# The 64-channel remainders of two token tiles in the two row halves of TensorE: gate product and attention values of a vision tower

## The chip, the cores and the metric

The kernel runs on one core of one Trainium2 chip. The metric is the device time of one launch in microseconds, the median of several runs. Everything is fp32.

## The reference

The 32 images of 3x96x96 are cut into 36 patches each, so there are 1152 tokens of 192 channels, which go through three stages:

```python
h = patches @ W.T + b
# stage 1, with its own layer norm ahead of it
x = x + sigmoid(r) * bi_wkv(decay, first, k, v) @ Wo.T     # k, v, r = ln1(x) @ Wk.T, Wv.T, Wr.T
n = ln2(x)
x = x + sigmoid(n @ Wr_f.T) * (square(relu(n @ Wk_f.T)) @ Wv_f.T)   # the feed-forward with its gate product
# stage 2, with its own layer norm ahead of it
q, k, v = ln(x) @ qkv_w.T + qkv_b       # 12 heads of 16 channels, 36 tokens of an image attend to each other
x = x + softmax(q k / 4) v @ proj_w.T + proj_b
x = x + mixture of 8 experts, the best 2 of each token
```

The change touches two of these products, the gate product `n @ Wr_f.T` and the values `ln(x) @ qkv_w[v].T`, each 1152 x 192 by 192 x 192.

## The kernel before, in words

The 1152 tokens are nine tiles of 128 tokens. For the feed-forward (kind "2") and the attention (kind "b") the tiles stand in four batches: tiles 0 and 1, 2 and 3, 4 and 5, and 6, 7 and 8. The normalised tokens are turned by TensorE (step `turn`), and ScalarE writes them to `HT`, channels on partitions: `HT[:, 0]` has channels 0 to 127, `HT[0:64, 1]` channels 128 to 191. For the kinds "2" and "b" ScalarE writes the last 64 channels a second time to `HT[64:128, 1]` (L794, behind L791 for the first two writes), because the products `kf` (first feed-forward layer) and `qk` (queries and keys) read them there.

A product over 192 channels is two matmuls into one bank. `over_channels` (L1389 and L1390) does both on the whole array of 128 rows, the second with weights whose lower 64 rows are zero. `side_by_side` (L1395 and L1398) takes two products with the same tokens: first the two matmuls over 128 channels (L1395), then the two over 64 channels (L1398), one in rows 0 to 63 of the array and one in rows 64 to 127, into different banks. Each fp32 matmul is two LDWEIGHTS and two MATMUL rows in the profile, so a "x4" is two matmuls.

All engines walk one written list of steps, `ORDER`, each doing its part of every step in that order and waiting on semaphores. `jobs_of` turns the list into a list of PSUM jobs, which go round the eight banks; a product starts when the bank's job of eight places earlier is freed. The steps that matter here are, for a batch or tile number g:

- `kf:0:g`, `kf:1:g`, `kf:2:g`: first layer for a batch, two of six blocks each. ScalarE squares the result (L869, L872).
- `rv:t`: for one tile, the gate product (`over_channels`, L1389 and L1390 on `rvw`), then six matmuls of the second layer (L1505), into one bank. Ahead of the first L1505 of a batch TensorE waits for the last square of the batch. Then ScalarE takes the tanh of the gate (L880) and VectorE multiplies (L1156).
- `ff:g`: VectorE adds the batch to the residual; then `stats:b`, `apply:b`, `turn:b` normalise it for the attention.
- `qk:g`: queries and keys of eight images, with a last product by `over_channels`; ScalarE writes queries (L885, L887) and then in `spread` the keys four times (L901).
- `vt:g`: for each tile of a batch, the values by `over_channels` (L1389 and L1390 on `qkvw`); ScalarE copies them (L909), SyncE stores them to DRAM and loads them back another way (`vl`).
- `sc`, `s`, `exp`, `pt`, `pv`, `ot`, `proj`: scores, softmax and the rest of the attention.

At the place that the change touches in the list the steps stand as `rv:4 apply:2:3 qk:0 spread:0:0 spread:1:0 turn:2:3 vt:1 rv:5 ff:2 kf:0:3`.

Of the kernel before, what the change touches and what calls it, by code (L numbers as in the profile page):

```python
# [18 lines left out]
B, NT, C = 32, 36, 192  # L19
# [31 lines left out]
def tiles_of(kind, g):  # L51

    return range(BATCH[kind][g], BATCH[kind][g + 1])
# [82 lines left out]
sub:1:1 wexp:1:0 wexp:1:1 kvr:1:2 wkv:1:3 sub:1:2 sub:1:3 wexp:1:2 wexp:1:3 wexp:1:4 apply:2:0 turn:2:0 wkv:1:4  # L136
wkv:1:5 kvr:2:2 wexp:1:5 kf:0:0 stats:2:1 apply:2:1 kf:1:0 kf:2:0 wkv:1:6 rc:1 wkv:1:7 turn:2:1 rv:0 rv:1 ff:0
stats:b:0 kf:0:1 kf:1:1 kf:2:1 wo:2 hx:2 apply:b:0 wo:3 hx:3 turn:b:0 stats:2:2 apply:2:2 rv:2 rv:3 turn:2:2 vt:0
kf:0:2 kf:1:2 kf:2:2 ff:1 stats:b:1 apply:b:1 stats:2:3 turn:b:1 rv:4 apply:2:3 qk:0 spread:0:0 spread:1:0 turn:2:3
vt:1 rv:5 ff:2 kf:0:3 kf:1:3 stats:b:2 apply:b:2 kf:2:3 sc:0:0 sc:1:0 s:0 vl:0:0 vl:1:0 s:1 s:2 exp:0 exp:1 exp:2 s:3  # L140
vm:0:0 vm:1:0 exp:3 s:4 exp:4 s:5 exp:5 rv:6 turn:b:2 rv:7 rv:8 pt:0 pt:1 ff:3 stats:b:3 apply:b:3 qk:1 pv:0
spread:0:1 spread:1:1 pv:1 vt:2 pt:2 turn:b:3 sc:0:1 s:6 exp:6 s:7 sc:1:1 exp:7 s:8 s:9 s:10 pt:3 vl:0:1 s:11 vm:0:1
qk:2 spread:0:2 spread:1:2 vt:3 exp:8 exp:9 exp:10 exp:11 ot:0 pv:2 ot:1 pv:3 sc:0:2 vl:1:1 s:12 s:13 pt:4 pt:5 s:14
# [13 lines left out]


FILL = "kvr:0:0=4 kvr:0:1=3 logits:2=3 turn:g:3=5 logits:3=3 rank=6 list=14 xt:0=11 xt:1=3"


def fillers():
# [65 lines left out]
def build(nc, xp, chan, const, tokw, tokb, kvrw, wow, kfw, rfw, vfw, qkvw, projw, projb, gatew,  # L228
# [13 lines left out]
    with ctx:  # L242
# [289 lines left out]
        def _(sp):  # L532
            def load(name, dst, src):
                sp.dma_start(dst, src).then_inc(loaded[name], 16)
# [19 lines left out]
            load("wow", WOWODD[C1:128, :], wow[C1:128, 1, :])  # L554
            load("kfw", KFW, kfw)
            load("rfw", RFW[:, 0, :], rfw[:, 0, :])
            load("rfw", RFW[0:C1, 1, :], rfw[0:C1, 1, :])
            load("vfw", VFW, vfw)
            for b in range(2):
                rows = 128 if b == 0 else C1  # L560
                thirds = qkvw[0:rows, b, :].rearrange("p (w c) -> p w c", w=3)
                load("qkvw", QKVW[0:rows, b, 0:256].rearrange("p (w c) -> p w c", w=2), thirds[:, 0:2, 0:128])
                load("qkvw", QKVW[0:rows, b, 256:384].rearrange("p (w c) -> p w c", w=2), thirds[:, 0:2, 128:C])
                load("qkvw", QKVW[0:rows, b, 384:], thirds[:, 2, :])
            load("qkvw", QKVW[C1:128, 1, 128:256], qkvw[C1:128, 1, C:C + 128])
            load("projw", PROJW[:, 0, :], projw[:, 0, :])
            load("projw", PROJW[0:C1, 1, :], projw[0:C1, 1, :])
# [83 lines left out]
        def _(pool):  # L651
# [9 lines left out]
            pool.sem_inc(cleared, 1)  # L661
            ch.then(pool.memset(HT[C1:128, 1, :], 0.0))
            ch.then(pool.memset(QKVW[C1:128, 1, 0:128], 0.0))
            ch.then(pool.memset(QKVW[C1:128, 1, 256:], 0.0))
            ch.then(pool.memset(WOW[C1:128, 1, :], 0.0))
            ch.then(pool.memset(OT1[C1:128, :], 0.0))
            ch.then(pool.memset(QT[C1:128, :, 1, 0:GT], 0.0))
            ch.settle()
            ch.step(pool.memset(WOWODD[0:C1, :], 0.0))
            pool.sem_inc(weights_cleared, 1)  # L670
            ch.then(pool.memset(RFW[C1:128, 1, :], 0.0))
            ch.then(pool.memset(GATEW[C1:128, 1, :], 0.0))
            ch.step(pool.memset(OT1[C1:C1 + 1, :], 1.0))
            pool.sem_inc(weights_cleared, 1)
# [694 lines left out]
        def _(pe):  # L1369
# [3 lines left out]
            def begin(job):  # L1373
                b, n = PLACE[job]
                if n:
                    pe.wait_ge(bank_free[b], n)
                return banks[:, b, :]

            def end(ins, job):
                ins.then_inc(bank_full[PLACE[job][0]], 1)  # L1380
# [6 lines left out]
            def over_channels(dst, moving, stationary):  # L1387

                mm(dst, stationary[0], moving[0], start=True, stop=False)  # L1389
                return mm(dst, stationary[1], moving[1], start=False, stop=True)  # L1390

            def side_by_side(dst, moving, stationary, jobs):
# [3 lines left out]
                for i, (ps, st, job) in enumerate(zip(dst, stationary, jobs)):  # L1396
                    r = slice(C1 * i, C1 * (i + 1))
                    end(mm(ps, st[1][r], moving[1][r], start=False, stop=True), job)  # L1398

            def w_(wt, lo, hi):  # L1400
                return wt[:, 0, lo:hi], wt[:, 1, lo:hi]

            def h_(lo, hi):
                return HT[:, 0, lo:hi], HT[:, 1, lo:hi]
# [6 lines left out]
                    mm(ps[:, 0:C], ident, CO[:, 0:C], start=True, stop=True)  # L1411

            seen = set()

            def need(*ns):
                for n in ns:
# [4 lines left out]
            for step in STEPS:  # L1421
# [73 lines left out]
                elif kind == "rv":  # L1495
# [1 line left out]
                    gg = batch_of("2", t)  # L1497
                    i = t - BATCH["2"][gg]
                    nth = ffs(STEPS, gg)[1] if ffs(STEPS, gg) else 0
                    ps = begin(("rv", t))  # L1500
                    over_channels(ps[0:T, 0:C], w_(RFW, 0, C), h_(T * t, T * (t + 1)))
                    if i == 0:
                        pe.wait_ge(kf_ready, HB * (nth + 1))
                    for m in range(HB):
# [31 lines left out]
                elif kind == "vt":  # L1536
                    need("qkvw")
                    turned_(pe, "b", g)
                    for t in tiles_of("b", g):
                        ps = begin(("vt", t))  # L1540
                        end(over_channels(ps[0:T, 0:C], w_(QKVW, 2 * C, 3 * C), h_(T * t, T * (t + 1))), ("vt", t))
                elif kind == "pt":
                    p = g
                    ps = begin(("pt", p))
                    keep_busy(ps, *step)
                    gg, q = divmod(p, GI // 2)
                    pe.wait_ge(p_ready, NR * (gg + 1))
                    for s in range(NS):
                        ins = pe.transpose(ps[0:108, 128 * s:128 * (s + 1)], SS[gg % 2][:, q, 108 * s:108 * (s + 1)], ident)  # L1549
                    end(ins, ("pt", p))  # L1550
                elif kind == "pv":
                    p = g
                    ps = begin(("pv", p))
                    keep_busy(ps, *step)
                    taken(pe, ("pt", p))
                    gg, q = divmod(p, GI // 2)
                    pe.wait_ge(v_masked[2 * gg + q // 2], HS)

                    for s in range(NS):
                        for a in range(2):  # L1560
                            ins = mm(ps[64 * a:64 * a + 64, SW * s:SW * (s + 1)], PT[:, p % 2, 128 * s + 64 * a:128 * s + 64 * a + 64],  # L1561
                                     VS[:, 2 * q + a, SW * s:SW * (s + 1)], start=True, stop=True)
                    end(ins, ("pv", p))
                elif kind == "ot":
                    p = g
                    ps = begin(("ot", p))
                    keep_busy(ps, *step)
                    taken(pe, ("pv", p))
                    pe.transpose(ps[:, 0:128], O[:, p % 2, 0:128], ident)
                    end(pe.transpose(ps[0:C1, 128:256], O[:, p % 2, 128:C], ident), ("ot", p))  # L1570
                elif kind == "proj":
                    need("projw")
                    for i, t in enumerate(tiles_of("g", g)):
                        ps = begin(("proj", t))
                        if i == 0:
                            keep_busy(ps, *step)
                        for p in range(T * t // (2 * NT), (T * t + T - 1) // (2 * NT) + 1):
                            taken(pe, ("ot", p))
                        end(over_channels(ps[0:T, 0:C], w_(PROJW, 0, C), [o[:, T * t:T * (t + 1)] for o in OT]), ("proj", t))
                elif kind == "logits":  # L1580
                    need("gatew")
                    ps = begin(("lg", g))
                    keep_busy(ps, *step)
                    turned_(pe, "g", g)
                    for i, t in enumerate(tiles_of("g", g)):
                        ins = over_channels(ps[0:T, E * i:E * (i + 1)], w_(GATEW, 0, E), h_(T * t, T * (t + 1)))
                    end(ins, ("lg", g))
# [186 lines left out]
```

## Time and profile before

| what | value |
|---|---|
| timed runs | 339.0, 341.5 and 342.07 us, median 341.5 us |
| span of the profiled execution, first to last instruction | 338.8 us |
| TensorE busy | 304.0 us, 90% of the span |
| VectorE, ScalarE, GpSimd busy | 59%, 55%, 24% of the span |
| mean granted TensorE clock | 0.973 |

The profiled execution has its span alone on record. The run of 339.0 us is the timed one that stands nearest to it, 0.2 us above; that much lies around the span.

### The profile page before, as it was taken

How to read it: one execution, taken by the hardware profiler on the slowest of the kernel's cores; microseconds unless marked ns; L12 is line 12 of the kernel's file. 1: busy time of each engine (PE TensorE's matmuls, PEld its weight loads, DVE VectorE, ACT ScalarE, POOL GpSimd, SP SyncE). 2: the span in 40 equal slices, each digit the busy share in tenths (PEclk: the TensorE clock that was granted, in tenths of full speed). 3: DMA queues.
4: the chain of work that ended last, by engine and by line, in shares of the span. 5: the costliest groups of instructions: out<-in, count | busy, mean ns of one | idle time of the engine just before them, and what ended most of it. 6: DMA issues, size and time to landing. Idle time of an engine off the chain costs nothing.

```text
span 338.8 us, 7332 instructions
## 1 busy us (share of the span) xinstructions
PE 304.0 (90%) x2495; PEld 257.4 (76%) x2495; DVE 198.4 (59%) x529; ACT 187.2 (55%) x491; POOL 82.6 (24%) x88
## 2 busy tenths in 40 slices
PE   8997996689698999999988999999999999999940
PEld 5985784467467696859766788798999999999930
DVE  0734998797997663145666888876244444444240
ACT  1044444924669647668778997224655555555420
POOL 9710002000000102010100001113345666666332
PEclk9999999959979999999999999999999999999995
DMA  7990000000000069169713343223123333333222
GB/s 218 359 319 10 0 3 0 1 0 2 0 0 0 0 216 333 38 175 291 231 45 82 86 116 126 80 61 103 46 41 56 57 56 57 51 53 52 28 28 23
DMA packets 24112, 29.18 MB, mean 86 GB/s; under 512 B 6138, under 2 KB 19818, under 8 KB 24074
## 3 DMA queue, kind: packets, MB, share of 16 engines
q1 hardware_dynamic: 20186, 23.87, 23.5%
q0 software_dynamic: 3888, 4.81, 9.1%
q8 instruction: 23, 0.38, 0.5%
q14 instruction: 15, 0.12, 0.1%
HBM read 23.56 MB, written 5.11 MB: 85 GB/s over the span
## 4 chain that ended last, share of the span: by engine, by line
PE 52%; DVE 14%; DMA 10%; ACT 9%; issue 7%; SPq 3%; POOL 2%; POOLq 1%; DVEq 0%; ACTq 0%
PE banks L1666 7%; DMA out<-ffn 6%; PE banks L1637 6%; PE banks L1505 5%; PE banks L1389 5%; PE banks L1395 4%; PE banks L1390 4%; PE banks L1646 3%; PE banks L1398 2%; ACT patch L901 2%; PE banks L1472 2%; DMA patch<-in_xp 2%; PE banks L1473 2%; PE banks L1549 1%; PE banks L1561 1%
## 5 line engine op out<-in xcount | busy, mean ns | idle before, releaser
L689 POOL TENSOR_TENSOR rs<-va,consts 128x4 f32<-128x4 f32 (+3 forms) x16 | 14.6, 914 | 187.3 <-DVE va L1040 99.3
L972 ACT ACTIVATE ffn<-banks,ffn 128x128 f32<-128x128 f32 x120 | 33.1, 376 | 29.8 <-PE banks L1646 24.4
L721 POOL DMA_INDIRECT out<-ffn x20 | 32.4, 1622 | 37.0 <-DMA out<-ffn 27.5
L1666 PE MATMUL banks<-arena,ffn 128*128 x240 | 41.1, 327 | 0.0
L1666 PEld LDWEIGHTS banks<-arena,ffn 128*128 128x128 f32 x240 | 38.7, 190 | 0.3 <-issue 0.2
L711 POOL DMA_INDIRECT vs<-xh_scratch,ffn x21 | 21.2, 1010 | 18.6 <-issue 8.2
L791 ACT ACTIVATE ht<-banks,chans 128x256 f32<-128x256 f32 (+3 forms) x32 | 16.9, 584 | 10.1 <-PE banks L1445 9.8
L1505 PE MATMUL banks<-rvw,ffn 128*128 128x192 f32 x108 | 19.2, 328 | 1.1 <-ACT ffn L872 1.1
L1338 DVE TENSOR_SCALAR kvrw<-patch,ffn 128x192 f32 x20 | 6.6, 329 | 22.8 <-issue 13.3
L1430 PEld LDWEIGHTS banks<-arena,patch 128*128 128x128 f32 x108 | 17.8, 190 | 1.9 <-issue 1.0
L1430 PE MATMUL banks<-arena,patch 128*128 128x192 f32 x108 | 19.0, 329 | 0.2
L1505 PEld LDWEIGHTS banks<-rvw,ffn 128*128 128x128 f32 x108 | 17.7, 190 | 1.7 <-ACT ffn L872 1.7
L1411 PE MATMUL banks<-consts 128*128 128x192 f32 x104 | 18.8, 330 | 0.0
L1445 PE MATMUL banks<-consts,xh 128*128 128x128 f32 (+1 forms) x72 | 10.9, 278 | 8.0 <-ACT xh L775 7.3
L962 ACT ACTIVATE ffn<-banks,chans 128x128 f32<-128x128 f32 x21 | 9.6, 458 | 13.8 <-PE banks L1625 13.6
L1472 PE MATMUL banks<-arena,consts 128*128 128x288 f32 x48 | 15.6, 407 | 1.6 <-issue 1.6
L1411 PEld LDWEIGHTS banks<-consts 128*128 128x128 f32 x104 | 16.7, 190 | 0.1
L1389 PE MATMUL banks<-ht,kvrw 128*128 128x288 f32 x40 | 14.8, 455 | 1.4 <-ACT ht L791 1.4
L1445 PEld LDWEIGHTS banks<-consts,xh 128*128 128x128 f32 (+1 forms) x72 | 7.6, 126 | 11.1 <-issue 9.7
L1637 PE MATMUL banks<-ffn,rvw 128*128 128x128 f32 x120 | 15.9, 282 | 0.0
L1395 PE MATMUL banks<-ht,ffn 128*128 128x256 f32 (+1 forms) x48 | 15.3, 442 | 0.6 <-issue 0.5
L1473 PE MATMUL banks<-arena,minus 128*128 128x288 f32 x48 | 15.5, 405 | 0.0
(233 smaller groups left out, 701.3 us busy)
## 6 DMA issues: line engine op xcount, KB each, us to landing
arena<-in_w SPq DMA_DIRECT2D x8, 576.0 KB, 7.6
patch<-in_xp SPq DMA_DIRECT2D x8, 384.0 KB, 6.2
arena<-in_w1a SPq DMA_DIRECT2D x8, 384.0 KB, 7.0
vs<-v_scratch SPq DMA_DIRECT2D x24, 114.8 KB
arena<-in_w1b SPq DMA_DIRECT2D x16, 96.0 KB, 5.8
out<-h SPq DMA_DIRECT2D x1, 864.0 KB
ffn<-in_kfw SPq DMA_DIRECT2D x1, 768.0 KB, 7.8
patch<-in_b SPq DMA_DIRECT2D x1, 768.0 KB, 4.5
```

Source lines behind the costliest of these rows:

```text
L711: pool.indirect_dma_start(XG[j % 3], None, xh_dram[:, :], bass.IndirectOffsetOnAxis(ap=IG[:, j:j + 1], axis=0)).then_inc(gathered[j % 3], 16)
L721: pool.indirect_dma_start(out[:, :], bass.IndirectOffsetOnAxis(ap=IS[:, j:j + 1], axis=0), YG[j % 2], None, compute_op=ALU.add).then_inc(s ...
L972: ins = A(HST[j % 2][:, 128 * m:128 * (m + 1)], ps[:, 128 * (m % 3):128 * (m % 3 + 1)], ACT.Gelu, bias=BIAS[j % 4][:, m:m + 1])
L1389: mm(dst, stationary[0], moving[0], start=True, stop=False)
L1395: mm(ps, st[0], moving[0], start=True, stop=False)
L1411: mm(ps[:, 0:C], ident, CO[:, 0:C], start=True, stop=True)
L1430: ins = mm(ps[0:T, 0:C], XP[:, g, k, :], tw[:, k, :], start=(k == 0), stop=(k == KP - 1 and g not in TOK_BY_ACT))
L1472: mm(ps, ident, plus[:, images, :], start=True, stop=False)
L1473: end(mm(ps, MINUS[:, :], here(m)[:, images, :], start=False, stop=True), job)
L1505: ins = mm(ps[0:T, C:2 * C], KF[:, m, T * i:T * (i + 1)], VFW[:, m, :], start=(m == 0), stop=(m == HB - 1))
L1637: ins = mm(ps[m // 3][:, 128 * (m % 3):128 * (m % 3 + 1)], we[:, 128 * m:128 * (m + 1)], xt[:, 0, :], start=first and m % 3 == 0, stop=not ...
L1666: ins = mm(ps[:, 0:C], HST[j % 2][:, 128 * k:128 * (k + 1)], W2[:, bass.ds(e, 1), C * k:C * (k + 1)], start=(k == 0), stop=(k == HB - 1))
```

## The change

`rv` and `vt` no longer do a tile alone. `twins` cuts a batch into pairs, and where the batch has three tiles the first one stands alone: 0 and 1, 2 and 3, 4 and 5, 6, 7 and 8. A new helper, `stand_together`, does the matmuls over 128 channels of both tiles in the whole array, and then the two over 64 channels in the row halves, one tile in rows 0 to 63 and the other in rows 64 to 127. The tokens are the stationary operand, the weights (192 columns) the moving one, as before. For a tile that stands alone the second matmul has 64 rows, not 128. In `rv` the gate products of both tiles now stand ahead of both tiles' L1505, and both banks are taken ahead of them.

The weights must then stand in both halves, so the loads of `RFW` and of the value part of `QKVW` bring 128 rows, not 64, and the zeroing of these rows by GpSimd is left out. In `ORDER` the step `rv:5` goes from behind `vt:1` to behind `rv:4`; nothing else in the list changes.

```diff
-... rv:4 apply:2:3 qk:0 spread:0:0 spread:1:0 turn:2:3
-vt:1 rv:5 ff:2 kf:0:3 kf:1:3 ...
+... rv:4 rv:5 apply:2:3 qk:0 spread:0:0 spread:1:0 turn:2:3
+vt:1 ff:2 kf:0:3 kf:1:3 ...
...
+def twins(kind, g):
+    tiles = list(tiles_of(kind, g))
+    if len(tiles) % 2:
+        yield tiles[:1]
+    for i in range(len(tiles) % 2, len(tiles), 2):
+        yield tiles[i:i + 2]
...
-            load("rfw", RFW[0:C1, 1, :], rfw[0:C1, 1, :])
+            load("rfw", RFW[:, 1, :], rfw[:, 1, :])
...
-                load("qkvw", QKVW[0:rows, b, 384:], thirds[:, 2, :])
+                load("qkvw", QKVW[:, b, 384:], qkvw[:, b, 2 * C:])
...
-            ch.then(pool.memset(QKVW[C1:128, 1, 256:], 0.0))
+            ch.then(pool.memset(QKVW[C1:128, 1, 256:384], 0.0))
...
-            ch.then(pool.memset(RFW[C1:128, 1, :], 0.0))
...
+            def stand_together(dst, moving, tiles, jobs=()):
+                for ps, t in zip(dst, tiles):
+                    mm(ps, HT[:, 0, T * t:T * t + T], moving[0], start=True, stop=False)
+                for i, (ps, t) in enumerate(zip(dst, tiles)):
+                    r = slice(C1 * i, C1 * (i + 1))
+                    ins = mm(ps, HT[r, 1, T * t:T * t + T], moving[1][r], start=False, stop=True)
+                    if jobs:
+                        end(ins, jobs[i])
...
                 elif kind == "rv":
...
-                    ps = begin(("rv", t))
-                    over_channels(ps[0:T, 0:C], w_(RFW, 0, C), h_(T * t, T * (t + 1)))
+                    both = next(ts for ts in twins("2", gg) if t in ts)
+                    if t == both[0]:
+                        begun = {u: begin(("rv", u)) for u in both}
+                        stand_together([begun[u][0:T, 0:C] for u in both], w_(RFW, 0, C), both)
+                    ps = begun[t]
                     if i == 0:
                         pe.wait_ge(kf_ready, HB * (nth + 1))
...
                 elif kind == "vt":
...
-                    for t in tiles_of("b", g):
-                        ps = begin(("vt", t))
-                        end(over_channels(ps[0:T, 0:C], w_(QKVW, 2 * C, 3 * C), h_(T * t, T * (t + 1))), ("vt", t))
+                    for both in twins("b", g):
+                        ps = [begin(("vt", t))[0:T, 0:C] for t in both]
+                        stand_together(ps, w_(QKVW, 2 * C, 3 * C), both, [("vt", t) for t in both])
```

## Rows read from the trace of the kernel before

**Rows 1.** The page, busy time, share of the span and instructions of each engine.

```profile
PE 304.0 (90%) x2495; PEld 257.4 (76%) x2495; DVE 198.4 (59%) x529; ACT 187.2 (55%) x491; POOL 82.6 (24%) x88
```

**Rows 2.** The chain that ended last: start us, us, what.

```profile
143.81 1.53 PE banks L1395 x4
...
164.91 0.96 ACT patch L901 x2
...
167.01 0.55 ACT vt L909 x2
```

**Rows 3.** Stretches: length, busy by engine, PEclk, DMA share, GB/s.

```profile
143.80:163.90 20.10, 20.09 (x191) 14.93 (x192) 10.96 (x38) 14.46 (x36) 1.01 (x1) 1.00 0.85 241
```

**Rows 4.** Timeline of `vt:1` and what follows it: start us, us, instructions, idle before.

```profile
139.58 0.49 PE L1389 MATMUL banks<-qkvw,ht 128*128 128x192 f32 x2
...
140.88 0.49 PE L1389 MATMUL banks<-rvw,ht 128*128 128x192 f32 x2
```

**Rows 5.** Timeline of the first layer, batches 2 and 3.

```profile
129.18 1.13 PE L1395 MATMUL banks<-ht,ffn 128*128 128x256 f32 x4
...
130.24 0.70 PE L1398 MATMUL banks<-ht,ffn 64*128 64x256 f32 x4
...
130.87 1.13 PE L1395 MATMUL banks<-ht,ffn 128*128 128x256 f32 x4
...
146.12 1.56 PE L1395 MATMUL banks<-ht,ffn 128*128 128x384 f32 x4
...
148.45 1.56 PE L1395 MATMUL banks<-ht,ffn 128*128 128x384 f32 x4
```

**Rows 6.** Timeline of TensorE from `rv:4` to `qk:0`.

```profile
133.06 0.49 PE L1389 MATMUL banks<-rvw,ht 128*128 128x192 f32 x2
...
134.04 2.22 PE L1505 MATMUL banks<-rvw,ffn 128*128 128x192 f32 x12 [0.17 <-ACT ffn L872]
...
136.10 1.13 PE L1395 MATMUL banks<-ht,qkvw 128*128 128x288 f32 x4
```

**Rows 7.** Timeline of ScalarE between `qk:0` and `kf:0:3`.

```profile
139.12 0.49 ACT L887 ACTIVATE qt<-banks,chans 64x288 f32<-64x288 f32 x1 [0.67 <-PE banks L1390]
139.52 2.15 ACT L901 ACTIVATE patch<-banks,kb 128x288 f32<-128x288 f32 x4
...
141.70 1.23 ACT L791 ACTIVATE ht<-banks,chans 128x384 f32<-128x384 f32 x2
142.94 0.67 ACT L794 ACTIVATE ht<-banks,chans 64x384 f32<-64x384 f32 x1
```

**Rows 8.** Timeline around `rv:0` and `rv:1`.

```profile
105.49 2.22 PE L1505 MATMUL banks<-rvw,ffn 128*128 128x192 f32 x12 [0.93 <-ACT ffn L872]
...
109.64 0.56 ACT L794 ACTIVATE ht<-banks,chans 64x256 f32<-64x256 f32 x1
...
110.41 1.10 PE L1395 MATMUL banks<-ht,ffn 128*128 128x256 f32 x4
```

**Rows 9.** Timeline of TensorE, its three longest pauses before 200 us.

```profile
58.28 0.63 PE L1445 MATMUL banks<-consts,xh 128*128 128x128 f32 x4 [2.61 <-ACT xh L775]
...
68.72 0.98 PE L1481 MATMUL banks<-wow,arena 128*128 128x192 f32 x2 [3.27 <-DVE arena L1134]
...
93.93 0.63 PE L1445 MATMUL banks<-consts,xh 128*128 128x128 f32 x4 [4.04 <-ACT xh L775]
```

**Rows 10.** Stretches around these pauses, as in rows 3.

```profile
56.00:66.00 10.00, 6.34 (x28) 4.50 (x28) 6.85 (x13) 8.82 (x17) 1.53 (x2) 1.00 0.00 1
66.00:80.00 14.00, 11.28 (x40) 8.81 (x41) 12.71 (x15) 5.90 (x14) 0.00 (x0) 0.76 0.00 0
88.00:104.00 16.00, 11.75 (x50) 7.82 (x49) 14.87 (x18) 11.17 (x22) 0.69 (x1) 0.89 0.00 0
```

**Rows 11.** Timeline of TensorE behind `vt:0` and behind `vt:3`.

```profile
127.51 1.10 PE L1395 MATMUL banks<-ht,ffn 128*128 128x256 f32 x4 [0.36 <-issue]
...
178.36 0.93 PE L1532 MATMUL banks<-patch,qt 32*64 32x72 f32 x64 [0.63 <-ACT vt L909]
```

More of the change, by code:

```diff
@@ L138 @@
 stats:b:0 kf:0:1 kf:1:1 kf:2:1 wo:2 hx:2 apply:b:0 wo:3 hx:3 turn:b:0 stats:2:2 apply:2:2 rv:2 rv:3 turn:2:2 vt:0
-kf:0:2 kf:1:2 kf:2:2 ff:1 stats:b:1 apply:b:1 stats:2:3 turn:b:1 rv:4 apply:2:3 qk:0 spread:0:0 spread:1:0 turn:2:3
-vt:1 rv:5 ff:2 kf:0:3 kf:1:3 stats:b:2 apply:b:2 kf:2:3 sc:0:0 sc:1:0 s:0 vl:0:0 vl:1:0 s:1 s:2 exp:0 exp:1 exp:2 s:3
+kf:0:2 kf:1:2 kf:2:2 ff:1 stats:b:1 apply:b:1 stats:2:3 turn:b:1 rv:4 rv:5 apply:2:3 qk:0 spread:0:0 spread:1:0 turn:2:3
+vt:1 ff:2 kf:0:3 kf:1:3 stats:b:2 apply:b:2 kf:2:3 sc:0:0 sc:1:0 s:0 vl:0:0 vl:1:0 s:1 s:2 exp:0 exp:1 exp:2 s:3
 vm:0:0 vm:1:0 exp:3 s:4 exp:4 s:5 exp:5 rv:6 turn:b:2 rv:7 rv:8 pt:0 pt:1 ff:3 stats:b:3 apply:b:3 qk:1 pv:0
@@ L1413, in _ @@
             seen = set()
+            begun = {}
             def need(*ns):
```

## The prediction, made before the changed kernel ran

> **What bounds the kernel now.** I read the busy shares first, then the chain of work that ended last, then the stretch in which the change lies, and last the timeline of single steps. TensorE is busy for 90% of the span, far ahead of the others [rows 1], so a cheaper product can help at all only where TensorE itself is late. The chain says where: from 143.81 us on it runs through TensorE, beginning with the first matmul of `kf:0:3`, and only about 164.91 us does it pass to ScalarE (the spread of the keys, then the copy of `vt:2`) [rows 2]. Between 143.80 and 163.90 us TensorE is busy for 20.09 of 20.10 us, with no other engine above 14.46 [rows 3]. The reader is to see that there is no slack here: whatever moves the start of `kf:0:3`, or lengthens an `rv` after it, moves the end by as much.
>
> **What a pair costs.** In the whole array four matmuls of 192 columns take 140.88 - 139.58 = 1.30 us, 0.325 us each [rows 4]. The new pair has the form of the first feed-forward layer: two matmuls over 128 rows, then two over 64 rows side by side. That round takes 130.87 - 129.18 = 1.69 us at 256 columns and 148.45 - 146.12 = 2.33 us at 384 [rows 5]. The 128 further columns cost 0.64 us. A full-height matmul costs 0.325 / 192 x 128 = 0.217 us for 128 columns, so 0.64 is three passes and not four: the two half-height matmuls do run at the same time. But three passes of 256 columns are 1.28 us, and 0.41 us of the round are left, whatever the width. They lie at the two changes of form, into the halves and back, where no weights are loaded behind a running matmul. For 192 columns: 1.69 - 0.32 = 1.37 us. So **a pair costs 1.37 us in place of 1.30, 0.07 more**, and a tile that stands alone 2 x 0.325 + 0.41 = 1.06 in place of 0.65, 0.41 more. Bounds: if the change of form were hidden, a pair would save 0.325 and a lone tile cost nothing; if the halves ran one after the other, a pair would cost 0.40 more. I take the round measured in this kernel, which is the same form with the same banks apart.
>
> The page "TensorEngine Tiling (Array Packing)" of the Trainium skill gives, under "Theoretical Speedup", up to twofold for a contraction of at most 64, and under "Key Properties" that a change of tiling mode drains the engine. By the first alone each pair would be 0.325 us shorter and the sum below 1.3 us smaller; the trace agrees with the second, with 0.41 us for in and out.
>
> **Place by place.** (1) `rv:0` and `rv:1`: TensorE waits 0.93 us for the squares ahead of the first L1505 [rows 8]. Both gate products fit ahead of it, 1.37 against 0.65 + 0.93 = 1.58. The second tile's L1505 then ends 0.65 earlier, but the next work, `kf:0:1` at 110.41, follows the second write of `HT` on ScalarE, which ends at 109.64 + 0.56 = 110.20 [rows 8] and comes behind other ScalarE work, not behind `rv:1`. Gain 0; at most the 0.2 between the two.
>
> (2) `rv:2` and `rv:3`: 0.07, on the path, for `turn:2:2` and then `kf:0:2` follow.
>
> (3) `vt:0`: 0.07 longer, ahead of a wait of 0.36 us [rows 11]. Nothing; without that cover 0.07.
>
> (4) `rv:4`, and `rv:5` which now stands beside it. This is the large term. Today the gate product begins at 133.06, the first L1505 at 134.04, `qk:0` at 136.10 [rows 6]. Then: 133.06 + 1.37 = 134.43 (the squares, waited for until 134.04 now, are done), two sets of six L1505 are 12 x 0.325 = 3.90, and `qk:0` begins at 138.33, 2.23 us later. TensorE's work has not grown by that; it was moved forward. What it leaves behind is the question. `kf:0:3` waits for ScalarE's last write of the turned batch. ScalarE waits for TensorE at the last product of `qk:0` (0.67 idle), then has no gap: L887 from 139.12, the spread 2.15 us from 139.52, the turned batch 1.23 + 0.67 from 141.70, to 143.61 [rows 7], and `kf:0:3` begins at 143.81 [rows 2]. All of that follows `qk:0`, so it moves by 2.23 too. Today TensorE does `rv:5` under it (from 140.88 [rows 4], ended just before the release). With `rv:5` gone, TensorE has `turn:2:3` and `vt:1` alone and then stands still: `vt:1` begins at 139.58 + 2.30 = 141.88, ends about 143.2 (1.37 less the way back, plus 0.16 of pipeline), and `kf:0:3` begins at 143.81 + 2.30 = 146.11. **A new pause of 2.9 us** stands where there was none, and 2.23 is the price on the path. `vt:1`'s own 0.07 is hidden in it.
>
> The other queues that `rv:5` is moved past: ScalarE's tanh now stands ahead of L885, where ScalarE waits for TensorE anyway; VectorE's multiply stands ahead of `apply:2:3`, whose result TensorE wants only after `qk:0`, whose round (0.41 and three passes of 288 columns, 1.88 us) and last product cover it; without that cover its delay would come on top. `ff:2`, `stats:b:2` (with GpSimd's power) and `apply:b:2` come earlier, but `turn:b:2` stands behind `kf:2:3` and `rv:6` on TensorE, so this gains nothing. SyncE has no part in `rv`; it waits for `vt:1`'s copy, 2.3 us later, and its loads move with it. Taking both banks of a pair at once costs nothing: their jobs of eight places earlier end before the turn ahead of the pair.
>
> (5) `rv:6` stands alone: 0.41, in the stretch without slack [rows 3]. `rv:7` and `rv:8`: 0.07.
>
> (6) `vt:2`: 0.07 behind the chain, which passes there to ScalarE's spread; its copy begins at 167.01 [rows 2] and the last result comes 1.30 - (1.37 - 0.2) = 0.13 earlier. `vt:3`: 0.41 + 0.07 = 0.48, ahead of a wait of 0.63 us for the copies [rows 11]. Nothing; without the cover 0.48.
>
> (7) Loads and zeroing: 64 rows more of 768 bytes, twice, 96 KB, at the rate of rows 3 (241 GB/s) 0.4 us of transfers in the first tens of microseconds; the first reader is `rv:0` at 104. GpSimd has two writes less or shorter there, and nobody late waits for them. Between a gain and a loss I see no way for either to reach the path: 0.
>
> Sum on the path: 0 + 0.07 + 2.23 + 0.41 + 0.07 = **2.8 us**.
>
> **The clock.** The pause has a second price. TensorE's three longest pauses before this one are 2.61, 3.27 and 4.04 us [rows 9]. Around the first the granted clock stayed at 1.00 (2.4 GHz); around the other two the mean was 0.76 over 14 us and 0.89 over 16 us [rows 10]. At half (1.2 GHz) for the rest of the mean, that is 2 x 0.24 x 14 = 6.7 us and 2 x 0.11 x 16 = 3.5 us at half, and half of each is lost at most: 3.4 and 1.8 us. My pause of 2.9 lies halfway between the one that kept the clock and the first that lost it; behind it stands `kf:0:3`, where TensorE sets the end. As ScalarE's evictions there have slack, what the clock takes is lost in full. I forecast that the clock falls more often than not, at the smaller price, since this pause is shorter than both, 1.7. **Forecast: 2.8 + 1.7 = 4.5 us more.** The profiled span of 338.8 would become 343.3. The run of 339.0 stands nearest to that span; I put the difference on the median of 341.5: 346.0.
>
> **Rivals.** *The clock holds.* The 2.61 row speaks for it. Then 2.8 remains: 344.3. Chance 0.30.
>
> *The shift is taken up later: no change.* One mechanism: the store and reload of the values behind `vt:2` is awaited on the chain after 167 us; if its end were set by the expert weights' transfers, which load the DMA engines to 0.85 in rows 3, and not by the copy, 2.8 us would vanish there, and the time stay at 341.5. It decides from the point where those transfers end later than the reload was asked for plus its own length. Against it: SyncE issues them from one list, behind the loads of the values that follow `vt:1`, so they move with the shift. 0.06.
>
> *The change of form costs nothing at 192 columns.* Pairs (2) and (5) give -0.325 each, the lone `rv:6` nothing, and (4) is 0.975 ahead of the same release of the squares at 134.04, so `qk:0` begins at 137.94: +1.84. Sum +1.2: 342.7. Both rounds of rows 5 speak against it. 0.05.
>
> *The halves run one after the other.* Three pairs on the path cost 0.325 more, 1.0 in all: 345.3 with the clock held and 347.0 without. The width law of rows 5 speaks against it. 0.04.
>
> **How the numbers follow.** The forecast has 0.55, with its own range from 346.0 to 347.7 (the dearer clock price of 3.4). The range takes in the rivals down to 342.7 and is widened by 0.6 at both ends, the distance between the median and the slowest run: about 342.1 to 348.3; only the case of no change lies outside. Over 1%, about what a measurement of this kernel can tell from no change, is 3.4 us. Slower by more: the forecast nearly whole and a fifth of the clock-held case, 0.58. Within: most of the clock-held case, the free change of form and the taken-up shift, 0.37. Faster: 0.05, a remnant, since no case above leads there.
>
> **What would show it.** Right: an idle entry of about 2.9 us ahead of the first L1395 of `kf:0:3`, `rv:5`'s L1505 directly behind those of `rv:4`; pairs of 1.37 us with half-height rows in the place of L1390; no L1505 wait in the first batch longer than 0.3; a granted clock under 1 behind the pause. Wrong: `kf:0:3` following `vt:1` without a pause, so that ScalarE was not what it waits for; pairs shorter than 1.2 us; or an end moved less than `kf:0:3`'s start, which means slack after it that rows 3 don't show.

## The result and the profile after

The changed kernel takes **347.27 us** (median of 4 runs, 345.68 to 348.05) against 341.66 of the kernel before in the same comparison (4 runs): ratio 1.0198, interval 1.0156 to 1.024. It is slower, by 5.6 us between the medians and by 6.8 if the ratio is put on 341.66. The forecast was 4.5 us more: the direction was right and so was the place of the larger part, the size too small. The profiled execution took 346.96 us with a span of 345.0, against 338.8 before: 6.2 us more.

The page of the kernel after: busy time, then the chain that ended last by engine and by line.

```profile
PE 306.9 (89%) x2495; PEld 255.1 (74%) x2495; DVE 197.9 (57%) x529; ACT 187.6 (54%) x491; POOL 83.4 (24%) x87
...
PE 37%; DMA 17%; DVE 15%; issue 13%; ACT 9%; POOL 4%; DVEq 2%; SPq 1%; POOLq 1%; ACTq 0%
DMA out<-ffn 14%; PE banks L1527 5%; PE banks L1403 4%; PE banks L1397 3%; PE banks L1449 3%; PE banks L1398 3%; PE banks L1406 2%; POOL vs L719 2%; ACT patch L909 2%; PE banks L1491 2%; PE banks L1492 2%; DMA patch<-in_xp 1%; PE banks L1571 1%; PE banks L1583 1%; PE banks L1464 1%
```

Set against [rows 1], TensorE does the same number of instructions and is busy for 2.9 us more. The same two lines of the page of the kernel before, the second cut by the page itself, show something that the prediction did not look at:

```profile
PE 52%; DVE 14%; DMA 10%; ACT 9%; issue 7%; SPq 3%; POOL 2%; POOLq 1%; DVEq 0%; ACTq 0%
PE banks L1666 7%; DMA out<-ffn 6%; PE banks L1637 6%; PE banks L1505 5%; PE banks L1389 5%; PE banks L1395 4%; PE banks L1390 4%; PE banks L1646 3%; PE banks L1398 2%; ACT patch L901 2%; PE banks L1472 2%; DMA patch<-in_xp 2%; PE banks L1473 2%; PE banks L1549 1%; PE banks L1561 1%
```

The scatters of the experts' results (`out<-ffn`) went from 6% to 14% of the chain, though the change edits nothing there. So there are two stories, one in the stretch of the change and one behind 230 us.

**The stretch of the change.** Timeline of TensorE in the kernel after (start us, us, instructions, idle before): the first batch, `kf:0:2`, then from `rv:4` with `rv:5` to `sc`, and the copies behind `vt:3`.

```profile
105.16 4.17 PE L1527 MATMUL banks<-rvw,ffn 128*128 128x192 f32 x24 [0.41 <-ACT ffn L880]
110.08 1.10 PE L1403 MATMUL banks<-ht,ffn 128*128 128x256 f32 x4 [0.75 <-issue]
...
127.26 1.10 PE L1403 MATMUL banks<-ht,ffn 128*128 128x256 f32 x4 [0.49 <-issue]
...
132.80 0.82 PE L1411 MATMUL banks<-rvw,ht 128*128 128x192 f32 x4
133.55 0.60 PE L1414 MATMUL banks<-rvw,ht 64*128 64x192 f32 x4
134.07 4.17 PE L1527 MATMUL banks<-rvw,ffn 128*128 128x192 f32 x24
138.08 1.13 PE L1403 MATMUL banks<-ht,qkvw 128*128 128x288 f32 x4
...
142.30 0.59 PE L1414 MATMUL banks<-qkvw,ht 64*128 64x192 f32 x4
145.80 2.90 PE L1403 MATMUL banks<-ht,ffn 128*128 128x384 f32 x4 [2.90 <-issue]
148.63 1.08 PE L1406 MATMUL banks<-ht,ffn 64*128 64x384 f32 x4
...
154.30 1.46 PE L1554 MATMUL banks<-patch,qt 32*64 32x72 f32 x96
...
182.19 0.93 PE L1554 MATMUL banks<-patch,qt 32*64 32x72 f32 x64 [0.49 <-ACT vt L917]
```

The pair is there (half-height rows L1414), it takes 134.07 - 132.80 = 1.27 us, the two sets of `L1527` stand together, and ahead of `kf:0:3` stands the new pause of 2.90 us. From `kf:0:1` to `kf:0:3` it is 145.80 - 110.08 = 35.72 us, against 143.81 - 110.41 = 33.40 before [rows 2, 8]. ScalarE is what `kf:0:3` waits for, in the order of [rows 7], later by 2:

```profile
141.10 0.50 ACT L895 ACTIVATE qt<-banks,chans 64x288 f32<-64x288 f32 x1 [0.67 <-PE banks L1398]
141.50 2.16 ACT L909 ACTIVATE patch<-banks,kb 128x288 f32<-128x288 f32 x4
143.69 1.23 ACT L799 ACTIVATE ht<-banks,chans 128x384 f32<-128x384 f32 x2
144.93 0.67 ACT L802 ACTIVATE ht<-banks,chans 64x384 f32<-64x384 f32 x1
```

Behind the pause the first four matmuls of `kf:0:3` take 2.90 us where they took 1.53 [rows 2]. The stretch (length, busy time by engine, granted clock, DMA share, GB/s) tells why: a mean clock of 0.79, where the same 8 us of the kernel before (144 to 152) show 1.00.

```profile
144.00:152.00 8.00, 6.20 (x17) 2.65 (x17) 0.09 (x1) 3.83 (x9) 0.00 (x0) 0.79 0.40 102
```

At the start of `sc` the delay has grown from 1.99 us (145.80 - 143.81) to 3.52 (154.30 less 150.78 before); the first expert's gather, which ends the start-up on GpSimd's timeline, comes 3.88 later (236.13 less 232.25):

```profile
236.13 1.22 POOL L719 DMA_INDIRECT vs<-xh_scratch,ffn  x1 [6.62 <-DVE ffn L1314]
```

**The expert stage.** From that gather to the end of the span it is 345.0 - 236.13 = 108.87 us, where the kernel before took 338.8 - 232.25 = 106.55: **another 2.3 us** in code that nobody touched. All of it lies between the start of the first scatter and that of the last, 333.39 - 249.05 = 84.34 us before (L721) and 339.53 - 252.81 = 86.72 after (L729), on GpSimd's timelines:

```profile
249.05 1.63 POOL L721 DMA_INDIRECT out<-ffn  x1 [1.82 <-DVE ffn L1340]
...
333.39 1.55 POOL L721 DMA_INDIRECT out<-ffn  x1 [2.69 <-DMA out<-ffn]
...
252.81 1.63 POOL L729 DMA_INDIRECT out<-ffn  x1 [1.83 <-DVE ffn L1348]
...
339.53 1.55 POOL L729 DMA_INDIRECT out<-ffn  x1 [2.73 <-DMA out<-ffn]
```

The chain of the kernel before runs through TensorE there until 294 us, and only then through the scatters; a scatter's transfer stands with 3.49 to 3.77 us in it:

```profile
232.25 1.22 POOL vs L711
...
245.06 3.90 PE banks L1666 x24
248.96 1.34 PE banks L1637 x12
...
294.05 1.29 PE banks L1646 x12
...
302.61 3.74 DMA out<-ffn
...
329.14 3.49 DMA out<-ffn
```

In the kernel after it runs through the scatters from the first one, and two of them are long:

```profile
252.81 3.53 DMA out<-ffn
...
261.92 3.60 DMA out<-ffn
...
266.31 4.89 DMA out<-ffn
...
272.00 3.60 DMA out<-ffn
...
280.89 4.13 DMA out<-ffn
```

From one scatter's start to the next it is usually 4.24 to 4.85 us in the kernel after; behind 266.31 it is 5.69 and behind 280.89 it is 4.92.

### The profile page after: what moved, and what is told of

It reads as the page before. It is cut to its first block, busy times and chain, and to the rows that moved or that the text cites. A ratio compares the mean times of both kernels' runs of the same rounds, so it can differ in the third digit from the quotient of the medians.

```text
span 345.0 us, 7338 instructions
## 1 busy us (share of the span) xinstructions
PE 306.9 (89%) x2495; PEld 255.1 (74%) x2495; DVE 197.9 (57%) x529; ACT 187.6 (54%) x491; POOL 83.4 (24%) x87
## 3 DMA queue, kind: packets, MB, share of 16 engines
HBM read 23.66 MB, written 5.11 MB: 83 GB/s over the span
## 4 chain that ended last, share of the span: by engine, by line
PE 37%; DMA 17%; DVE 15%; issue 13%; ACT 9%; POOL 4%; DVEq 2%; SPq 1%; POOLq 1%; ACTq 0%
DMA out<-ffn 14%; PE banks L1527 5%; PE banks L1403 4%; PE banks L1397 3%; PE banks L1449 3%; PE banks L1398 3%; PE banks L1406 2%; POOL vs L719 2%; ACT patch L909 2%; PE banks L1491 2%; PE banks L1492 2%; DMA patch<-in_xp 1%; PE banks L1571 1%; PE banks L1583 1%; PE banks L1464 1%
## 5 line engine op out<-in xcount | busy, mean ns | idle before, releaser
L729 POOL DMA_INDIRECT out<-ffn x20 | 33.4, 1668 | 38.5 <-DMA out<-ffn 29.4
L1403 PE MATMUL banks<-ht,ffn 128*128 128x256 f32 (+1 forms) x48 | 16.1, 461 | 4.1 <-issue 4.1
L1527 PE MATMUL banks<-rvw,ffn 128*128 128x192 f32 x108 | 18.9, 331 | 0.4 <-ACT ffn L880 0.4
L1177 DVE TENSOR_REDUCE mx<-banks 128x8 f32<-128x288 f32 x24 | 10.8, 450 | 13.9 <-PE banks L1554 13.8
L1527 PEld LDWEIGHTS banks<-rvw,ffn 128*128 128x128 f32 x108 | 17.4, 190 | 1.6 <-issue 0.9
L1403 PEld LDWEIGHTS banks<-ht,ffn 128*128 128x128 f32 x48 | 9.0, 206 | 9.9 <-issue 8.6
```

What stands on the lines that cost most here:

```text
L729: pool.indirect_dma_start(out[:, :], bass.IndirectOffsetOnAxis(ap=IS[:, j:j + 1], axis=0), YG[j % 2], None, compute_op=ALU.add).then_inc(s ...
L1403: mm(ps, st[0], moving[0], start=True, stop=False)
L1527: ins = mm(ps[0:T, C:2 * C], KF[:, m, T * i:T * (i + 1)], VFW[:, m, :], start=(m == 0), stop=(m == HB - 1))
```

## The experiments

The theories, each with what it should show: the prediction's own (the moved `rv:5` opens the pause, and the pause brings the clock down); its rival, that the change of form costs by itself, wherever pairs and lone tiles stand; and a third, that something behind the start-up became slower. The third was split later: in D, TensorE's instruction fetches fall into the scatters because the program's length moved; in E, GpSimd's own edit (one instruction fewer, a wider load of the gate weights) has changed its order of transfers. Each profile is read at the same places. All in us:

| kernel | `kf:0:1` to `kf:0:3` | `kf:0:1` to first gather | expert stage | scatters over 4.9 | pause, clock behind it |
|---|---|---|---|---|---|
| before | 33.40 | 121.84 | 106.55 | none | 0.17, kept |
| after | 35.72 | 126.05 | 108.87 | 5.69, 4.92 | 2.90, fell |
| before again | 33.40 | 120.98 | 106.78 | none | 0.17, kept |
| order alone | 36.01 | 124.81 | 107.11 | none | 2.78, fell |
| pairs, old order | 33.60 | 121.60 | 107.94 | 5.83 | none |
| pause filled | 35.60 | 123.77 | 109.52 | 5.92, 5.11 | filled, kept |
| after again | 35.71 | 125.33 | 107.82 | 5.57 | 2.89, fell |
| values alone | 33.40 | 120.95 | 106.66 | none | 0.17, kept |
| lone tiles whole | 35.72 | 123.37 | 108.49 | 5.95 | 2.90, kept |
| turned batch first | 33.52 | 122.39 | 108.64 | 5.72, 4.95 | 0.70, kept |
| before, 8 later | 33.41 | 121.01 | 107.65 | 5.81 | 0.18, kept |
| after, 8 earlier | 35.72 | 126.48 | 106.95 | none | 2.90, fell |
| before, kept busy | 33.32 | 121.94 | 108.84 | 5.57, 5.08 | 0.17, kept |
| both mended | 33.52 | 122.55 | 106.85 | none | 0.70, kept |

The second column holds a stall of TensorE of 0.4 to 1.5 us between 169 and 177 us that some profiles have and others of the same kernel lack (before 0.81, after 0.40, turned batch first 1.44, after 8 earlier 1.54, both mended 0.44). The profile names no engine for it. In all five it stands behind the same number of TensorE's instructions in the trace, 1985, though the step there is not the same, and TensorE goes on 1.4 to 1.6 us after the end of a packet of instructions (more on these packets under D). In the nine profiles without the stall that packet had ended 1.7 us or more before the place. This reads as TensorE waiting for its own instructions; no run forces it, so it stays a reading, and it is not put down to the change.

**Before again** (no edit).

> The kernel before, profiled a second time. From the turn ahead of rv:0 to the first gather of the expert stage it should again take 129.0 us, and from there to the end of the span 106.55 us was seen. If the 2.3 us that the expert stage of the changed kernel took longer came by chance (theory A), this second profile has an expert stage anywhere between 106 and 109 us; if the change itself lengthens the expert stage (theory B), this one stays within 0.5 us of 106.55.

338.91 us (338.43 to 340.28), ratio 0.9975 (0.9951 to 0.9998). The stages repeat: 33.40 exactly, the expert stage within 0.23. That 33.40 is what the others are read against.

**The order alone**: whole products as before, with `rv:5` behind `rv:4`.

```
-... rv:4 apply:2:3 qk:0 ... turn:2:3
-vt:1 rv:5 ff:2 kf:0:3 ...
+... rv:4 rv:5 apply:2:3 qk:0 ... turn:2:3
+vt:1 ff:2 kf:0:3 ...
```

> The kernel before with rv:5 moved behind rv:4 and nothing else: both tiles' products stay in the whole array. Theory A (the move makes the pause, the half-height form adds little): qk:0 2.6 us later, a pause of about 3.2 us ahead of kf:0:3, a fall of the clock worth 1.5 us, first gather 3.5 to 4.5 us later than before, so 345 to 346 us. Theory C (the half-height form is what costs, the move is free): within 0.5 us of the time before.

342.99 us, ratio 1.0089 (1.0057 to 1.0122): 3.0 us slower without one pair in it, though less than the 345 to 346 expected. Its TensorE:

```profile
138.57 1.13 PE L1395 MATMUL banks<-ht,qkvw 128*128 128x288 f32 x4
...
146.29 2.90 PE L1395 MATMUL banks<-ht,ffn 128*128 128x384 f32 x4 [2.78 <-issue]
```

The pause and the fallen clock come from the order. `kf:0:3` is even 0.3 us later than after the full change, so the pair there costs nothing.

**Pairs in the old order**: the change, with `rv:4` and `rv:5` apart, each alone.

```
+    if (kind, g) == ("2", 2):
+        yield tiles[:1]
+        yield tiles[1:]
+        return
```

> The changed kernel with rv:5 left behind vt:1, so that tiles 4 and 5 stand alone in their gate products (second matmul on 64 rows); all other pairs stay. Theory A: no pause over 0.5 us ahead of kf:0:3, clock held there, 0.24 + 0.1 for the two lone tiles, 0.07 + 0.41 + 0.07 for the rest: first gather 0.9 us later than before, time 342 to 343 us. Theory C: first gather 3 us or more later, since there are more changes of form than in the changed kernel.

No pause; `kf:0:3` comes 0.2 us later than before, and one scatter is long. In time 342.98 us (340.49 to 345.11), ratio 1.0114 (1.0041 to 1.0188). The profile is of the run of 340.49 and cannot tell why the others took 341.68 to 345.11. Their mean granted clock was lower (0.970, 0.966 and 0.964 against 0.973), but the kernel before also has a run at 0.964, with 338.57 us: where the clock fell decides, and that isn't seen. This one stays open.

**The pause filled** with 8 idle products ahead of `kf:0:3`, so that TensorE works while it waits.

```
-FILL = "kvr:0:0=4 ...
+FILL = "kf:0:3=8 kvr:0:0=4 ...
...
+                    keep_busy(ps[0], *step)
```

> The changed kernel with eight idle matmuls of 192 columns (2.6 us) in the pause ahead of kf:0:3; they write a bank that kf:0:3 then overwrites. Theory A: kf:0:3 starts at the same point, the clock stays at its higher level, first gather 1.5 us earlier than in the changed kernel, 2.7 us later than before: 344 to 346 us. If the pause does not cost the clock, no difference from the changed kernel.

344.12 us, ratio 1.0156 (1.0077 to 1.0236). The first gather comes at 123.77 instead of 126.05 (0.40 of it the stall) and 125.33. The clock held, as the stretch (columns as above) shows, 1.00 in the third place from the end,

```profile
142.00:150.00 8.00, 7.96 (x34) 4.81 (x34) 0.74 (x3) 5.27 (x13) 0.28 (x1) 1.00 0.30 76
```

and on TensorE's timeline `kf:0:3` has its 1.53 us back:

```profile
144.71 1.53 PE L1403 MATMUL banks<-ht,ffn 128*128 128x384 f32 x4
```

From `kf:0:3` to `sc` it is 6.97 us here, as in the kernel before, against 8.50 and 8.61 in the two profiles of the kernel after. So 1.5 to 1.6 us of the loss are the clock's. But this kernel has the longest expert stage of all, 109.52, with two long scatters, and gives it back.

**After again** (no edit).

> The changed kernel, profiled a second time. The pause ahead of kf:0:3 should again be 2.9 us, and from kf:0:1 to the first gather 126.0 us (121.8 before) if the clock falls behind the pause, 124.5 if it does not. Theory A (the longer expert stage came by chance): from the first gather to the end anywhere from 106.5 to 109.5 us. Theory B (the half-height kernels have a longer expert stage, as the three profiled so far had 107.9 to 109.5 and the three without 106.5 to 107.1): again over 107.9 us.

Its four runs go from 341.45 to 347.07 (median 346.7; before 339.25), too far apart for a ratio. The run of 341.45 had a mean clock of 0.977, the others 0.962 to 0.968.

**The values alone**: pairs in `vt` only.

```
+                    for both in twins("b", g):
+                        ps = [begin(("vt", t))[0:T, 0:C] for t in both]
+                        stand_together(ps, w_(QKVW, 2 * C, 3 * C), both, ...)
```

> The kernel before with only the values (vt) in the row halves, with their wider load; gate products and order as before. Theory A: all four places are hidden, from kf:0:1 to the first gather 121.8 us as before, time within 0.5 us of before. Theory B: the expert stage over 107.9 us and so the time 1 to 2 us longer, although the work ahead of it has not moved.

339.66 us, ratio 1.0002 (0.9972 to 1.0033): nothing, as the prediction's covers for `vt:0`, `vt:2` and `vt:3` say. On its timeline the pair of `vt:0` still has a wait of 0.48 behind it:

```profile
126.36 0.82 PE L1412 MATMUL banks<-qkvw,ht 128*128 128x192 f32 x4
127.11 0.60 PE L1415 MATMUL banks<-qkvw,ht 64*128 64x192 f32 x4
128.19 1.10 PE L1404 MATMUL banks<-ht,ffn 128*128 128x256 f32 x4 [0.48 <-issue]
```

**Lone tiles whole**: a tile without a partner goes through the whole array (both of its rounds over 128 rows, so its last 64 channels, which now stand in both halves, are counted twice).

```
+                if len(tiles) == 1:
+                    ins = over_channels(dst[0], moving, h_(T * t, T * t + T))
```

> The changed kernel with the tiles that stand alone (tile 6 of rv and of vt) done on the whole array; their last 64 channels are then counted twice, so their values differ. Theory A: rv:6 is 0.41 us shorter and nothing else moves: from kf:0:1 to the first gather 125.6 us with the clock fallen. If the change of form were hidden, no difference.

344.8 us, ratio 1.018 (1.0122 to 1.0238): as slow as the change. Its profile is worth more than its time: in the stretch around the pause the clock is 1.00,

```profile
144.00:152.00 8.00, 5.84 (x20) 2.63 (x20) 0.45 (x2) 5.20 (x13) 0.00 (x0) 1.00 0.38 102
```

and on the timeline the same pause of 2.90 us is followed by matmuls at full speed:

```profile
146.16 1.53 PE L1403 MATMUL banks<-ht,ffn 128*128 128x384 f32 x4 [2.90 <-issue]
```

From `sc` to `qk:1`, where the lone `rv:6` lies, it is 10.68 us here against 11.07 in the kernel after: its own change of form cost 0.39 there.

**The turned batch first**: the change, with `turn:2:3` ahead of the spreads of the keys on ScalarE.

```
-... qk:0 spread:0:0 spread:1:0 turn:2:3
+... qk:0 turn:2:3 spread:0:0 spread:1:0
```

> The changed kernel with turn:2:3 listed ahead of the two spreads, so that ScalarE writes the turned batch before it spreads the keys. Theory A (the pause is ScalarE's way from qk:0 to the turned batch): the pause shrinks by the 2.15 us of the spread to about 0.8, kf:0:3 starts 2.1 us earlier and the clock holds: from kf:0:1 to the first gather 122.5 us, 3.5 less than the changed kernel. Theory C (something else ahead of kf:0:3 is late, such as the bank or VectorE): the pause stays over 2 us.

The pause shrinks to 0.70 us, the clock holds, and `kf:0:3` is back at 33.52. Against [rows 7] the turned batch now goes ahead of the spread on ScalarE:

```profile
142.39 1.22 ACT L799 ACTIVATE ht<-banks,chans 128x384 f32<-128x384 f32 x2
143.62 0.67 ACT L802 ACTIVATE ht<-banks,chans 64x384 f32<-64x384 f32 x1
144.31 2.17 ACT L909 ACTIVATE patch<-banks,kb 128x288 f32<-128x288 f32 x4
```

Yet 342.95 us, ratio 1.0119 (1.0045 to 1.0194): the start-up is mended, the expert stage is not (108.64). By now ten profiles were split by their expert stage: the four without a long scatter at 106.6 to 107.1, the six with one or two at 107.8 to 109.5.

**The fetch (D).** The transfers of the 2 us from 268 to 270, in which the longest scatter of the kernel after is under way, show beside the scatter's queue (q0) one packet of another kind, instructions being loaded (q8; packets, MB, share):

```profile
q0 software_dynamic: 143, 0.13, 53.4%
q8 instruction: 1, 0.02, 5.0%
```

Each is 16 KB, and in the expert stage one comes every 8 to 18 us until 320 us. They go with TensorE's work: from the first of them to the 21st the traces of the kernel before and after record 5131 and 5124 instructions of TensorE (weight loads, matmuls, waits and the like), 257 and 256 to a packet. In all fourteen profiles every scatter of more than 4.9 us has a packet that begins 1.70 to 3.00 us into it, and each packet that begins 1.9 to 3.00 us in goes with a scatter of 4.8 to 5.95 us; one that begins 3.01 to 3.5 us in, as in the kernel before (3.18), leaves it at 4.75 or less. How many instructions TensorE has done by then is changed by the edits: the trace records 5449 in the kernel before and with the order alone, 3 more with the values alone, 6 more with the pairs in the old order and 7 more in the kernel after (a tile's second bank is waited for by an instruction of its own). D says: move TensorE's program by 8 instructions and the long scatter comes or goes with nothing else changed.

**Before, 8 later**: two more idle products behind `kvr:0:1`, at 25 us, 8 instructions of TensorE in all.

```
-FILL = "... kvr:0:1=3 ...
+FILL = "... kvr:0:1=5 ...
```

> The kernel before with two more idle matmuls (eight more TensorE instructions) in the pause of 1.03 us ahead of kvr:0:1, where TensorE waits anyway; all else as before. Theory D (the slow scatters of the half-height kernels come from TensorE's instruction fetches, which their seven further waits move against the scatters): a fetch now begins 2 to 3 us into a scatter, that scatter takes 5.5 to 6 us in place of 4.5, the expert stage takes 107.8 to 109.5 us and the time grows by 1 to 2 us. Theory E (the slow scatters come from the wider load of the gate weights or from the GpSimd instruction that was left out): no scatter over 4.9 us, expert stage 106.5 to 107.1, time as before.

340.74 us, ratio 1.0037 (1.0012 to 1.0062): slower by a little over 1 us, through two products that stand over 200 us ahead of the place and cost nothing up to the first gather (121.01). One scatter is now 5.81 long (260.85 to 266.66, GpSimd's timeline), with the packet in the 2.0 us behind 263.2 and none in the 2.2 ahead:

```profile
260.85 1.77 POOL L721 DMA_INDIRECT out<-ffn  x1 [2.80 <-DMA out<-ffn]
...
266.66 1.62 POOL L721 DMA_INDIRECT out<-ffn  x1 [1.42 <-DMA out<-ffn]
```

The same scatter with no edit (before again) takes 266.12 - 261.63 = 4.49; its packet begins 3.01 us into it, against 2.46 here. The time alone would be thin evidence: before again, with no edit, came out at 0.9975 with an interval that leaves out 1 as well.

**After, 8 earlier**: the reverse.

```
-FILL = "... kvr:0:1=3 ...
+FILL = "... kvr:0:1=1 ...
```

> The changed kernel with two idle matmuls (eight TensorE instructions) less ahead of kvr:0:1, where TensorE then waits as much longer; the seven further waits are so made up for in the position of TensorE's program. Theory D: no scatter over 4.9 us, expert stage 106.5 to 107.1 us, time 1 to 2 us under the changed kernel. Theory E: one or two slow scatters again, expert stage over 107.8.

No long scatter, expert stage 106.95, with all pairs and GpSimd's edit in it. Counted from the first gather, the packet that met the longest scatter of the kernel after began at 32.36 us; here it begins at 33.54, and in the kernel before at 33.47. The scatter itself starts at 30.18, 29.99 and 30.29: the packet moved, the scatter hardly. So E falls and D stands, in the profiles. In time 345.22 us, ratio 1.0149 (1.0098 to 1.02), against 1.0198 (1.0156 to 1.024) with the fetch in its bad place: lower by as much as D says, but the intervals overlap, so the times do not show it.

**Before, kept busy**: idle matmuls in the three early pauses of [rows 9], to try whether the clock lost there is worth having.

```
+FILL = "turn:a:2=6 wo:0=9 turn:2:0=11 kvr:0:0=4 ...
```

> The kernel before with idle matmuls in its three pauses of 2.6, 3.3 and 4.0 us (6, 9 and 11 of them, ahead of turn:a:2, wo:0 and turn:2:0), so that the clock should hold there as it held in the filled pause of the changed kernel. If the clock's fall costs half of the time at the lower level where TensorE has work: up to 3.0 + 1.7 us less, 335 to 337 us. If VectorE sets the pace of that part: under 1 us less. Its program is longer by 104 TensorE instructions, so a slow scatter or two may come or go (1.4 us each).

Not faster: 343.24 us, ratio 1.009 (1.005 to 1.0131). The clock held where [rows 10] show 0.76 and 0.89:

```profile
66.00:80.00 14.00, 13.74 (x69) 11.05 (x68) 11.14 (x12) 8.90 (x19) 0.00 (x0) 1.00 0.01 1
88.00:104.00 16.00, 13.15 (x67) 9.71 (x66) 14.86 (x18) 10.59 (x21) 0.70 (x1) 0.98 0.00 0
```

and `kf:0:1` came at 110.82, no earlier than without it (110.14 to 111.09 in the kernel before, before again, the values alone and before 8 later). VectorE is busy for 14.86 of the last 16 us, 14.87 in [rows 10], so it probably sets the pace there; no run shows it. The fetches then met two scatters.

**Both mended**: the turned batch first and 8 instructions fewer.

```
-... qk:0 spread:0:0 spread:1:0 turn:2:3
+... qk:0 turn:2:3 spread:0:0 spread:1:0
...
+FILL = "... kvr:0:1=1 ...
```

> The changed kernel with two things mended that cost it most: turn:2:3 ahead of the spreads (pause under 1 us, clock held) and two idle matmuls less ahead of kvr:0:1 (the instruction fetches where they are in the kernel before). What is left are the changes of form, 0.12 us ahead of kf:0:3 and 0.48 behind it. If the parts found so far add up: kf:0:1 to kf:0:3 33.5 us, to the first gather 121.9 us, no scatter over 4.9 us, expert stage 106.5 to 107.1, time 339.5 to 341 us and so 0.2 to 0.5% over before. If something of the half-height form itself is still unaccounted for, 342 us or more.

341.75 us (339.64 to 344.75), ratio 1.0056 (1.0023 to 1.009). Pause 0.70, no long scatter, expert stage 106.85. The ratio lies a little above the 0.2 to 0.5% expected from adding up the parts, so not all of what is left has a name: of the 2% a half per cent is left, and it is still not faster than the kernel before. No version was.

## Why the prediction was right at its place and missed a second one

*A pair.* 1.37 forecast, 1.27 measured, against 1.30 in the whole array. The change of form is there and eats the saving; it was overrated by 0.1. Behind `rv:4` the two sets of `L1527` make up for that, 138.08 - 134.07 = 4.01 us against 3.90 forecast, so that the 2.23 holds in part because two misses cancel. Without a cost for the change of form the prediction once calls the sum 1.3 us smaller; its own rival, at +1.2 against 2.8, comes to 1.6. The Trainium skill's page "TensorEngine Tiling (Array Packing)" says under "Key Properties" that a change of tiling mode drains the engine; the pair in this trace agrees, with one of four passes saved and 0.03 us of time.

*`rv:0` and `rv:1`.* Right in the sum, not in the marker: the wait for the squares went from 0.93 [rows 8] to 0.41 (0.3 had been named), and `kf:0:1` came 0.33 earlier, within what profiles of the same code differ.

*`vt:0`, `vt:2`, `vt:3`, loads.* Right, hidden: the values alone cost nothing, and the waits of [rows 11] still stand with 0.49 each.

*`rv:4` with `rv:5`.* Right: 2.32 from `kf:0:1` to `kf:0:3` against 0.07 + 2.23, the pause of 2.90 against 2.9, and the order alone brings both.

*The clock.* Right in this kernel: it fell, and `sc` is 1.53 later than `kf:0:3` explains, against 1.7. That the size came so near is partly luck: it was carried over from another stretch, behind a pause of 4.04 us, where the working gave 1.8. And with a pause of 2.78 to 2.90 it fell in four profiles and held in one, so it stays a matter of chance by execution, as the rival had it. The row that spoke for the rival is a single execution too: the pause of 2.61 us at 58 us, which kept the clock in [rows 10], stands with 2.59 to 2.61 in thirteen of the profiles (kept busy fills it), and the clock was at 1.00 around it in four and at 0.69 to 0.83 in nine, among them the kernel before with no edit (before again, columns as above):

```profile
56.00:66.00 10.00, 7.36 (x28) 5.01 (x27) 7.47 (x19) 7.95 (x15) 2.02 (x2) 0.83 0.00 1
```

So the prediction's reading, that 2.9 us lies halfway between a pause that keeps the clock and one that loses it, rested on one execution.

*The lone `rv:6`, with the pair behind it.* Right: from `sc` to `qk:1`, 0.46 against 0.48.

From `kf:0:1` to the first gather that makes 125.95 (mean of after, after again, and after 8 earlier) against 121.2 (before, before again, values alone, and before 8 later): 4.75, where the forecast was 4.5; without the stalls named above it is 4.3.

**The step that failed** is the sentence that whatever moves `kf:0:3` "moves the end by as much". It took the expert stage for constant. That stage went from 106.8 (mean of the six profiles without a long scatter, 106.55 to 107.11) to 108.5 (mean of the eight with one or two), in the two profiles of the kernel after from 106.55 to 107.82 and 108.87: **1.3 to 2.3 us that had no term in the sum**. The scatters are awaited one by one on GpSimd, and there it has little slack against TensorE, as the two chains above show. The edit put 7 more waiting instructions into TensorE's program; its fetches moved, and met the scatters. With 4.5 on the path and this term the sum is 5.8 to 6.8; 5.6 (medians) to 6.8 (ratio) was measured.

What isn't shown: that each timed run had its long scatters (profiles are single executions), why the pairs in the old order vary so much, and why the medians of after again and of the kernel before lie 7.45 us apart, more than this sum, where the profiled spans differ by 6.1 and 6.2.

## What to carry to other kernels

Filling the array's idle rows pays only if it saves more than the change of form costs: at 192 columns one saved pass of 0.325 us buys nothing. To bring partners together, work must be moved, and the work that filled a wait is the dearest to move; look first at what the wait is for (here ScalarE's order, which one swap mended). And when an edit changes the number of instructions, compare the untouched stages of both traces before explaining the rest: a difference there can be where the instruction fetches fall.

## What the runs showed that was not expected

- One 16 KB instruction fetch lengthens a scatter from about 4.5 us to as much as 5.95 when it begins 1.9 to 3.0 us into it (14 profiles), and not when it begins later; 8 instructions of TensorE, far from there, switch it on (expert stage 106.78 to 107.65) and off (108.87 to 106.95). The Trainium skill's page "Runtime: NRT & Kernel Launch" tells under "Instruction fetch mechanics" of refills in blocks of 16 KiB, with the cost of crossing from one to the next mostly hidden; the packet of 0.02 MB in this trace agrees with the block. Hidden it is not always here: the packet lengthens another transfer, and five of the fourteen profiles have the stall of 0.40 to 1.54 us in which TensorE seems to wait for such a packet itself.
- A pause of 2.78 to 2.90 us cost the clock in four profiles (0.79 over the 8 us from 144) and not in a fifth (1.00, lone tiles whole). Around the pause of 2.6 us at 58 us it was at 1.00 in four profiles and at 0.69 to 0.83 over 10 us in nine: by pauses of this length alone the clock of an execution cannot be told.
- A clock kept at 1.00 and 0.98 in place of 0.76 and 0.89 gained nothing where VectorE was busy for 14.86 of 16 us.
